# First feed-forward product of super tiles 4 to 7 as seven block products, in an eight-core attention and spiking feed-forward kernel

## What was changed

Super tiles 4 to 7 make the first product as seven block products too. The product is cut into eight units; a unit is 256 output channels of each half of the 4096, for all 512 tokens. Each of its seven products is eight matmuls of 256 moving columns. Products that can share a bank are accumulated in PSUM; ScalarE copies product 2 out before product 4 is added to it, and VectorE folds products 5 and 1 into that copy and adds it to two of the four quadrants. ScalarE rectifies and squares all four quadrants of the unit, interleaved with the gates of the super tile before. Weight sums are made by VectorE during super tiles 2 and 3; four of the seven go to DRAM and are streamed back through a new ring of four 512 KB slots, and the ring for the second product shrinks from eight slots to six. VectorE also makes five token sums for each of super tiles 4 to 7, and the last counted piece of super tiles 3 to 6 is counted during the next first product. The order in which PSUM banks are used is changed.

```diff
+S0 = 4
...
-    rest = [("fc", 0, n) for n in range(fc + 2, 32)] + [("fc", s, n) for s in range(1, NS) for n in CHUNKS]
+    rest = [("fc", 0, n) for n in range(fc + 2, 32)] + [("fc", s, n) for s in range(1, S0) for n in CHUNKS]
...
-RING_SLOTS = 8
+PROJ_SLOTS = 6
+NU = 8
+FC_SLOTS = 4
...
+def product_order():
+    order, ring = [], []
+    for s in range(S0, NS):
+        order += [(s, 0, m) for m in (2, 5, 1)]
+        ring += [("F", s, 0)]
+        for u in range(NU):
+            order += [(s, u, 4), (s, u, 3)]
+            if u + 1 < NU:
+                order += [(s, u + 1, m) for m in (2, 5, 1)]
+                ring += [("F", s, u + 1)]
+            order += [(s, u, 7), (s, u, 6)]
+            ring += [("L", s, u)]
+    return order, ring
...
+def act_pass(s, u, block):
+    return 4 * unit(s, u) + {(1, 0): 1, (0, 1): 2, (0, 0): 3, (1, 1): 4}[block]
...
-    pY = (pS[:, 0:512], pS[:, 512:1024], pO[:, 0:512], pO[:, 512:1024])
+    pY = (pO[:, 0:512], pO[:, 512:1024], pS[:, 0:512], pS[:, 512:1024])
     CHAIN = {2: 0, 4: 0, 7: 0, 5: 1, 3: 1, 6: 1, 1: 2}
-    chains = ((pY[0], pY[1], pT[:].bitcast(F32)), (pY[2], pY[3], pD[2][:]))
+    BANKS = ((pS[:, 0:512], pS[:, 512:1024], pT[:].bitcast(F32)), (pD[0][:], pD[1][:], pD[2][:]))
+    def unit_bank(s, u, m):
+        return BANKS[(s + u) % 2][CHAIN[m]]
+    def block_bank(s, g, m):
+        home = BANKS[s % 2] if s >= S0 - 1 else BANKS[0]
+        return (home[g], pY[g], BANKS[g][2])[CHAIN[m]]
...
+    B11, B12, B21, B22 = (xnc3[:, k0: k0 + 4, c0: c0 + 256] for k0, c0 in ((0, 0), (0, 256), (4, 0), (4, 256)))
+    moving_tokens = {1: X1, 2: B11, 3: X3, 4: X4, 5: B22, 6: B12, 7: B21}
...
+        def product(s, u, m):
+            n = unit(s, u)
+            bank = unit_bank(s, u, m)
+            if m == 2:
+                if u == 0:
+                    E.wait_ge(d_xn, 16 * (s + 1))
+                elif u == 1:
+                    E.wait_ge(v_ac, counted(4 * s - 4, 0))
+                else:
+                    E.wait_ge(a_r, act_pass(s, u - 2, (0, 0)))
+                piece = FC_RING_AT[("F", s, u)]
+                E.wait_ge(d_f[piece % FC_SLOTS], 16 * (piece // FC_SLOTS + 1))
+            elif m == 5:
+                if u == 1:
+                    E.wait_ge(v_ac, counted(4 * s - 2, 0))
+                elif u > 1:
+                    E.wait_ge(v_c, 2 * n - 2)
+            elif m == 1:
+                if s == S0:
+                    E.wait_ge(v_q1, u + 1)
+            elif m == 4:
+                E.wait_ge(a_k, n + 1)
+            elif m == 3:
+                E.wait_ge(v_k, n + 1)
+            elif m == 7:
+                E.wait_ge(a_r, act_pass(s, u, (1, 0)))
+                piece = FC_RING_AT[("L", s, u)]
+                E.wait_ge(d_f[piece % FC_SLOTS], 16 * (piece // FC_SLOTS + 1))
+            else:
+                E.wait_ge(a_r, act_pass(s, u, (0, 1)))
+            if u == 0 and m not in (2, 5):
+                E.wait_ge(v_x, 5 * (s - S0) + {1: 1, 3: 2, 4: 3, 6: 4, 7: 5}[m])
+            if m in (1, 3):
+                held = weight_block("fcA", 4 if m == 1 else 0, u)
+            elif m == 4:
+                held = weight_block("fcB", 4, u)
+            else:
+                slot = fc_slot(FC_RING_AT[("F" if m in (2, 5) else "L", s, u)])
+                held = slot.rearrange("p (k q c) -> p q k c", q=2, k=4)[:, 0 if m in (2, 7) else 1]
+            for b in range(2):
+                for kc in range(4):
+                    mm = E.matmul(bank[:, 256 * b: 256 * b + 256], held[:, kc, 128 * b: 128 * b + 128],
+                                  moving_tokens[m][:, kc, :], start=(b == 0 and kc == 0 and m in (1, 2, 5)),
+                                  stop=(b == 1 and kc == 3), skip_group_check=True)
+            mm.then_inc(p_k, 1)
...
+            if s > S0 - 1:
+                E.wait_ge(v_ac, 8 * s)
+            E.activation(A["tz"][:, 512 * g: 512 * g + 512], block_bank(s, g, 2), AF.Copy).then_inc(a_m, 1)
+        def take_unit_m2(s, u):
+            n = unit(s, u)
+            E.wait_ge(p_k, MADE[(s, u, 2)])
+            if n >= 2:
+                E.wait_ge(a_h, 32 * S0 + 4 * n - 4)
+            E.activation(tk[n % 2], four(unit_bank(s, u, 2)), AF.Copy).then_inc(a_k, 1)
+        def take_block(s, u, i, j):
+            m = {(1, 0): 4, (0, 1): 3, (0, 0): 7}[(i, j)]
+            done = act_pass(s, u, (i, j))
+            hr = A["hrl"][:, 512 * (done % 2): 512 * (done % 2) + 512]
+            if m == 7:
+                E.wait_ge(v_c, 2 * unit(s, u) + 1)
+            else:
+                E.wait_ge(p_k, MADE[(s, u, m)])
+            E.activation(hr, unit_bank(s, u, m), AF.Relu).then_inc(a_r, 1)
+            E.wait_ge(a_r, done)
+            E.activation(h_block(u, i, j), pair(hr), AF.Square).then_inc(a_h, 1)
+        def take_folded(s, u):
+            z, done = tk[unit(s, u) % 2], act_pass(s, u, (1, 1))
+            E.wait_ge(v_c, 2 * unit(s, u) + 2)
+            E.activation(z, z, AF.Relu).then_inc(a_r, 1)
+            E.wait_ge(a_r, done)
+            E.activation(h_block(u, 1, 1).rearrange("p b (a c) -> p b a c", a=2),
+                         z.rearrange("p (b a) c -> p b a c", b=2), AF.Square).then_inc(a_h, 1)
...
+            if s >= S0:
+                take_unit_m2(s, 0)
+                for u in range(NU):
+                    take_block(s, u, 1, 0)
+                    take_block(s, u, 0, 1)
+                    if u + 1 < NU:
+                        take_unit_m2(s, u + 1)
+                    take_block(s, u, 0, 0)
+                    take_folded(s, u)
+                    if 1 <= u <= 4:
+                        gate(TILES[4 * s - 5 + u])
...
+        def fc_weight_sums(u):
+            for dst, sem_stored, parts in (
+                    (fstage, d_qf, (("fcB", 0, "fcB", 4, ALU.add), ("fcA", 0, "fcA", 4, ALU.add))),
+                    (lstage, d_ql, (("fcA", 4, "fcB", 4, ALU.subtract), ("fcB", 0, "fcA", 0, ALU.subtract)))):
+                if u > 0:
+                    E.wait_ge(sem_stored, 16 * u)
+                for q, (left, k0, right, k1, how) in enumerate(parts):
+                    E.tensor_tensor(dst[:, :, 256 * q: 256 * q + 256], weight_block(left, k0, u),
+                                    weight_block(right, k1, u), how).then_inc(v_q, 1)
+        def kept_sum(u):
+            E.wait_ge(p_d, done_with(("fc", S0 - 1, 2 * u + 1)))
+            E.tensor_tensor(weight_block("fcA", 4, u), weight_block("fcA", 0, u), weight_block("fcB", 4, u),
+                            ALU.add).then_inc(v_q1, 1)
+        def token_sums(s, parts):
+            for k in parts:
+                if k == 0:
+                    E.wait_ge(d_xn, 16 * (s + 1))
+                    if s == S0:
+                        E.wait_ge(d_qf, 16 * NU)
+                        E.wait_ge(d_ql, 16 * NU)
+                    else:
+                        E.wait_ge(p_k, MADE[(s - 1, NU - 1, 6)])
+                if k >= 3:
+                    E.wait_ge(v_x, 5 * (s - S0) + 3)
+                out, left, right, how = ((X1, B11, B22, ALU.add), (X3, B12, B22, ALU.subtract),
+                                         (X4, B21, B11, ALU.subtract), (B12, B11, B12, ALU.add),
+                                         (B21, B21, B22, ALU.add))[k]
+                E.tensor_tensor(out, left, right, how).then_inc(v_x, 1)
+        def fold_first(s, u):
+            n = unit(s, u)
+            E.wait_ge(a_k, n + 1)
+            E.wait_ge(p_k, MADE[(s, u, 5)])
+            E.tensor_tensor(tk[n % 2], four(unit_bank(s, u, 5)), tk[n % 2], ALU.add).then_inc(v_k, 1)
+        def fold_second(s, u):
+            n = unit(s, u)
+            E.wait_ge(v_k, n + 1)
+            E.wait_ge(p_k, MADE[(s, u, 1)])
+            own(E.tensor_tensor(tk[n % 2], four(unit_bank(s, u, 1)), tk[n % 2], ALU.subtract))
+            return me[0]
+        def combine(s, u, folded):
+            n = unit(s, u)
+            E.wait_ge(v_me, folded)
+            E.wait_ge(p_k, MADE[(s, u, 7)])
+            c11, c22 = four(unit_bank(s, u, 7)), four(unit_bank(s, u, 6))
+            E.tensor_tensor(c11, c11, tk[n % 2], ALU.add).then_inc(v_c, 1)
+            E.wait_ge(p_k, MADE[(s, u, 6)])
+            E.tensor_tensor(tk[n % 2], c22, tk[n % 2], ALU.add).then_inc(v_c, 1)
+        def late_half(s, thresholds):
+            y = block_bank(s, 1, 6)
+            if 0 in thresholds:
+                last_sum(s, 6, 1)
+            spikes(4 * s + 3, 1, y, thresholds=thresholds)
...
+            elif s < S0:
+                left = TILES[4 * s - 4: 4 * s] if s - 1 in BLOCKED else [4 * s - 1]
+                for k, t in enumerate(left):
                     finish(t)
+                    if s == 2:
+                        fc_weight_sums(2 * k)
+                        fc_weight_sums(2 * k + 1)
             if s == 1:
                 for n in range(8, 20):
                     weight_sum(n)
                 E.wait_ge(d_ws[1], 16 * 10)
+            if s == S0 - 1:
+                for u in range(NU):
```

(147 more changed lines are left out.)

60 lines of the change are left out of this document (44 added, 16 removed).

## The program it belongs to

```python
# per core: x [4096, 1024]
xn = layernorm(x)
s = windowed_attention(xn @ w_qkv) @ w_out + b_out      # windows of 4 tokens, stride 2, summed
h = square(relu(xn @ W_fc.T))                           # [4096, 4096]
y = h @ W_proj.T                                        # [4096, 1024]
mem = 0; n = 0
for _ in range(5):                                      # spiking recurrence
    mem = 0.9 * mem + y - (mem > 1.0)
    n += (mem > 1.0)
out = x + s * silu(n / 5)
```

## Where the time went without the edit

| quantity | value |
|---|---|
| median of 3 runs | 1374.88 us |
| profiled execution, its own time | 1375.63 us |
| its span on the slowest core | 1374.1 us (cores 1360.5 to 1374.1 us) |
| TensorE matmul busy | 1344.7 us, 98% |
| VectorE busy | 694.4 us, 51% |
| ScalarE busy | 534.0 us, 39% |
| GpSimd busy | 137.8 us, 10% |
| chain that ended last, share of TensorE | 94% |
| chain that ended last, share of the first product (line 422) | 32% |
| granted TensorE clock, all 40 slices | 9 tenths or more |
| VectorE threshold pass, 128x512 from PSUM (line 887) | 684 ns mean |
| ring load of 512 KB (`prA<-ws_sc`), issue to landing | 5.9 us median |

### Its profile

One profiled execution on the slowest core, in us unless ns is written; L12 is line 12 of the kernel. 1 busy time (PEld: TensorE's weight loads), 2 busy tenths in 40 slices (PEclk: granted clock), 3 DMA queues, 4 the chain that ended last, 5 costly groups with the idle time before them and its releaser, 6 DMA issues.

```text
span 1374.1 us, 19882 instructions; the slowest of 8 cores (1360.5 to 1374.1 us)
## 1 busy us (share of the span) xinstructions
PE 1344.7 (98%) x6728; PEld 632.8 (46%) x6728; DVE 694.4 (51%) x1114; ACT 534.0 (39%) x908; POOL 137.8 (10%) x182
## 2 busy tenths in 40 slices
PE   7899999998999999999999999999999999999998
PEld 4444444444444454444444444444444444444444
DVE  2547566564654454076458148148148148238135
ACT  3443333332332345504713713713713713712721
POOL 0000010010100010000122012012012012011002
PEclk9999999999999999999999999999999999999999
DMA  8987877978867466225576446446436436436502
GB/s 221 303 180 145 157 157 158 160 128 148 169 108 143 80 215 197 94 100 198 203 230 204 138 138 215 138 136 216 139 125 217 149 121 217 153 114 199 178 1 108
DMA packets 122162, 219.94 MB, mean 160 GB/s; under 512 B 60624, under 2 KB 62032, under 8 KB 121040
## 3 DMA queue, kind: packets, MB, share of 16 engines
q0 software_dynamic: 34496, 108.01, 31.2%
q1 hardware_dynamic: 87568, 110.66, 28.5%
HBM read 181.03 MB, written 56.62 MB: 173 GB/s over the span
## 4 chain that ended last, share of the span: by engine, by line
PE 94%; DMA 3%; DVE 2%; issue 1%; ACT 0%; SPq 0%; DVEq 0%; ACTq 0%
PE pD L422 32%; PE pD L402 14%; PE pS L479 9%; PE pO L479 9%; PE pD L413 8%; PE pD L431 8%; PE pS L594 4%; PE pO L594 4%; DMA pwT<-pw 2%; PE pD L479 2%; PE pT L479 2%; PE pO L526 1%; PE pS L501 1%; DMA stA<-w_qkv 1%; DMA xs<-x 0%
## 5 line engine op out<-in xcount | busy, mean ns | idle before, releaser
L616 ACT ACTIVATE hrl<-pD 128x512 f32<-128x512 f32 x256 | 152.4, 595 | 355.6 <-PE pD L422 355.5
L422 PE MATMUL pD<-xnc,fcA 128*128 128x512 f16 x1024 | 240.9, 379 | 0.0
L402 PE MATMUL pD<-xnT,wq 128*128 128x512 f16 x1024 | 234.3, 383 | 5.6 <-DVE wq L837 4.2
L422 PE MATMUL pD<-xnc,fcB 128*128 128x512 f16 x1024 | 239.5, 379 | 0.0
L619 ACT ACTIVATE hsb<-hrl 128x512 bf16<-128x512 f32 x256 | 161.2, 630 | 23.8
L422 PEld LDWEIGHTS pD<-xnc,fcB 128*128 128x128 bf16 x1024 | 100.2, 98 | 120.8
L422 PEld LDWEIGHTS pD<-xnc,fcA 128*128 128x128 bf16 x1024 | 100.0, 98 | 119.6
L937 DVE TENSOR_TENSOR hsum<-hsb 128x1024 bf16<-128x1024 bf16 x120 | 77.8, 686 | 151.0 <-ACT hsb L619 127.2
L402 PEld LDWEIGHTS pD<-xnT,wq 128*128 128x128 bf16 x1024 | 98.5, 99 | 116.3 <-issue 11.3
L431 PE MATMUL pD<-wo,oT 128*128 128x512 bf16 x512 | 117.4, 383 | 2.0 <-ACT oT L655 2.0
L413 PE MATMUL pD<-wq,xnT 128*128 128x512 bf16 x528 | 118.9, 379 | 0.0
(11 more groups left out here) (122 smaller groups left out, 1415.0 us busy)
## 6 DMA issues: line engine op xcount, KB each, us to landing
prA<-ws_sc POOLq DMA_DIRECT2D x60, 512.0 KB, 5.9
prB<-ws_sc POOLq DMA_DIRECT2D x60, 512.0 KB, 5.7
xi<-x SPq DMA_DIRECT2D x32, 512.0 KB, 4.1
out<-xi SPq DMA_DIRECT2D x31, 512.0 KB, 5.3
xt<-x SPq DMA_DIRECT2D x24, 512.0 KB, 6.2
ws_sc<-stage SPq DMA_DIRECT2D x20, 512.0 KB, 2.7
xn_sc<-xnT POOLq DMA_DIRECT2D x8, 1024.0 KB, 6.6
st_sc<-stt SPq DMA_DIRECT2D x32, 256.0 KB, 2.3
```

Source lines behind the costliest of these rows:

```text
L402: mm = E.matmul(bank[:], A["wq"][:, base: base + 128], xnT[:, kc, c0: c0 + 512], start=(kc == 0), stop=(kc == 7))
L422: mm = E.matmul(bank[:], A["fcA" if part < 16 else "fcB"][:, w0: w0 + 128], A["xnc"][:, x0: x0 + 512], start=(kc == 0), stop=(kc == 7))
L616: E.activation(dst, pD[n % 3][:], AF.Relu if kind == "fc" else AF.Copy).then_inc(a_d, 1)
```

## On the chip

New time over old: 1.0755, so slower.

The kernel takes 1477.17 us (median of 4 runs, 1475.6 to 1481.01) against 1374.88 us (median of 3, 1372.13 to 1375.13) for the kernel before, timed beside it. The ratio is 1.0755, with a 95% interval of 1.0724 to 1.0785. It is slower by 102 us; the forecast was 9 us faster.

A forecast was written before the change was run, and what follows sets the result against it. The prediction took TensorE to bound the kernel where the change acts: 1375 - 25 + 8 + 5 + 3 + 2 = 1368 us, put at 1366 us because some waits overlap, range 1353 to 1380 us.

The forecast's parts named there:

- TensorE's work falls by 6.2 us in a super tile: First product: 256 matmuls, about 55.1 us, become 448 of 256 columns, 48.9 us; about 25 us less over four super tiles.
- ScalarE's passes pace a unit: New first products: 6.65 us with a gate exceeds TensorE's 6.1 us by about 0.5 us, 16 times, 8 us back.
- Four loads of weight sums for the next first product: Second product, DMA 91% busy: 2 MB more, 1 to 1.5 us of wait in each of super tiles 3 to 6, 5 us.
- The weight sums fall on VectorE while it has room: Super tiles 2 and 3: VectorE makes the weight sums while it has room; no time in the sum.
- Finishing tiles may stop VectorE for their reloads: Store and reload waits mid-unit delay TensorE 7 us or more in four super tiles, near 1380 us; slower overall 0.19.
- VectorE's folds, counting and finishing cost 3 us: Same units: late counting and finishing, which can wait for its loads, cost with the folds perhaps 3 us.
- pipeline starts and the refill of the projection weights 2 us: Pipeline starts, and the refill of the projection weights in super tile 7, together cost about 2 us.

## Looking back

### Why the prediction was wrong

The kernel was forecast to be 9 us faster and became 102 us slower. The main cause of the outcome is a new loop of waits between ScalarE and VectorE in the block form of the first product. In VectorE's queue the folds of the next unit stood ahead of the combination of the current one; they need ScalarE's copy of the next unit's product 2, and ScalarE needed the combination before it could go on to its next copy. ScalarE stood idle 2.43 us in each steady unit, 77.5 us over the 32 units; a unit took 8.83 us with a gate (the SiLU pass on a tile of the super tile before) and 7.88 without, where TensorE needs 6.1, and each first product of super tiles 4 to 7 took 68 to 69 us against 55.3 before: 53 of the 102 us. With VectorE's order alone changed, all passes kept, the idle time was 0.20 us, a unit with a gate 6.75 us, and the kernel went from a ratio of 1.0755 to 1.0484, 37 us less.

- *TensorE's work falls by 6.2 us in a super tile, because 256-column matmuls start 0.109 us apart.* Right where nothing stops them: 16 of them take 1.74 us.
- *ScalarE's passes pace a unit: 5.7 us, 6.65 us with a gate, which costs 8 us in all.* This is the step that failed. The passes were sized well: a unit with a gate took 6.75 us once the loop was open, and cutting the gates to 64 of their 1024 columns gave about 9 us in a kernel in which the loop, the early loads and the place of the weight sums had been put right. But the step took the sum of one engine's passes as the length of the unit. It did not follow the copy, fold, combination and rectify pass through both in-order queues, where from the start of the copy the first fold starts 0.75 us later, the second 0.86 us after that, the combination 0.61 us after that and ScalarE's rectify pass 0.78 us after that: 3.00 us, of which the copy takes 0.58. In place of the 8 us put down for ScalarE, the four first products together took 78 us more than TensorE's own 48.9 us each, which is 53 us more than before the change.
- *Four loads of weight sums for the next first product, in the middle of a second product whose DMA engines are nearly full, cost 1 to 1.5 us in each of four super tiles, 5 us.* The mechanism was right and the size was missed six times over. The DMA engines stood at 1.00 of their time, TensorE waited 4.1 to 6.9 us in each, and with stretches at half clock the stages became 6.7 to 9.7 us longer, 30.8 us in all. The 6.5 us put down for the transfer would be 7.1 us at the 297 GB/s read before the change. With these loads asked for after the last load of the second product instead, with the same bytes and slots, the ratio was 1.0563 and not 1.0755, 26 us less.
- *The weight sums fall on VectorE while it has room.* Wrong, and no time was put down for it. VectorE has the busy time, but four of the eight sets of sums waited 5.5 to 8.3 us for the store that frees their stage buffer, and the tiles to finish and the differences stand behind it: TensorE had one wait of 15.3 us, and super tile 2 became 17.6 us longer. With the sums spread over super tiles 2 and 3 the wait was gone, for about 16.5 us.
- *Finishing tiles may stop VectorE for their reloads, 7 us or more in a super tile, if things go badly.* It is real but it did not make the outcome: in super tiles 4 to 7 of the changed kernel VectorE waited for such a reload at most once on a core, 0.3 us. It showed only after the loop was open, with waits of up to 4.5 us on the slowest core with VectorE's order alone changed, and moving the finishing of two tiles one unit later gave about 12 us in a kernel with the other three waits removed.
- *VectorE's folds, counting and finishing cost 3 us, and pipeline starts and the refill of the projection weights 2 us.* The second product of super tile 7 became 1.6 us longer. The start was put too low: with all four waits removed the copy of the third unit still comes 8.43 us after that of the second, over 2 us more than TensorE's work for a unit, in each of four super tiles. What part of that the folds have is open.
- *No term for the clock.* TensorE's mean granted clock on the slowest core fell from 0.994 to 0.975, because matmuls right behind a wait ran at 1.2 GHz. It made the waits dearer than their length: a wait of 4.1 us was followed by eight matmuls at half clock, about 1.6 us more.

With all four waits removed the kernel was at a ratio of 1.0055 (1.0034 to 1.0076), still not faster. By the lengths of its units, ScalarE's gates and the start of the pipeline keep the first products of super tiles 4 to 6 at 54.4 to 55.0 us, and the second products of these super tiles, at 49.6 us or more against at most 48.6 before, take back what that saves. Whether it would gain with the gates moved to another stage was not tried.

### What to carry to other kernels

Before trusting a unit's length to the fullest engine's passes, write down each engine's queue for one unit and the next, and follow the handovers around: a pass on the next unit that stands ahead of a pass on this one can close a loop that no busy share shows. A stage at 91% of its DMA time had no room for a burst of four 512 KB loads here, and a buffer store and reload must be counted in the queue of whoever waits for it. A small cut of TensorE's work (6 us in 55) is easily lost when an engine beside it has under half a microsecond of slack in each unit.

### What the runs showed of the hardware

- A wait of TensorE of 4.1 us was followed by eight matmuls 0.43 us apart instead of 0.22, which cost about 1.6 us on top of the wait.
- The DMA engines moved up to 341 GB/s on this core at a busy share of 1.00. The Trainium skill, "Perfetto Trace Analysis", section "Roofline", puts a core's HBM share at 358 GB/s when both cores of a pair use it; the trace stays 5% below it.
- With the gates cut to 64 columns and TensorE running without a gap, its granted clock was 0.81 in stretches of 15 us on the slowest core, and for 37 us a core in the mean of the eight. Why it fell there and not with the full gates is open.
